# One list of 32 query tiles for both batches of an attention stage, with its stages rebuilt

**Profile.** The page is one execution under the profiler, slowest core; times in us unless marked ns, Lnnn a source line. Parts: engine busy times, 40 slices in busy tenths (PEclk is TensorE's granted clock), DMA queues, the critical chain, the costliest instruction groups (busy, mean ns, idle before and its releaser), DMA issues.

```text
span 1864.0 us, 26868 instructions
## 1 busy us (share of the span) xinstructions
PE 1741.3 (93%) x8530; PEld 1457.1 (78%) x8530; DVE 1291.2 (69%) x2360; ACT 1041.9 (56%) x2056; POOL 968.8 (52%) x1615
## 2 busy tenths in 40 slices
PE   5789956899959999999999999999999999999998
PEld 4679845688848888888888888888888888888886
DVE  3778756788776666666666667876666666666676
ACT  2567634677555555555555555655555555555553
POOL 4332115322462554848375485936566484846653
PEclk7999978999979999999999999999999999999999
DMA  4000000000030211112121211122221111211101
GB/s 117 24 18 24 16 14 12 24 18 13 9 63 19 50 35 35 46 30 58 22 52 34 35 46 28 41 57 79 87 72 34 35 46 34 57 23 46 35 12 57
DMA packets 92013, 72.57 MB, mean 39 GB/s; under 512 B 10976, under 2 KB 90080, under 8 KB 91872
## 3 DMA queue, kind: packets, MB, share of 16 engines
q1 hardware_dynamic: 91872, 70.85, 15.1%
HBM read 62.32 MB, written 8.52 MB: 38 GB/s over the span
## 4 chain that ended last, share of the span: by engine, by line
PE 69%; DVE 1%; issue 1%; ACT 0%; DVEq 0%; ACTq 0%
PE score_ps L1122 11%; PE score_ps L1124 11%; PE score_ps L1123 11%; PE tr_ps L1159 6%; PE tr_ps L1157 6%; PE tr_ps L1158 6%; PE o_ps L1157 3%; PE o_ps L1159 3%; PE m_ps L1157 3%; PE o_ps L1158 3%; PE m_ps L1158 3%; PE m_ps L1159 3%; PE score_ps L1169 0%; DVE h_lo L1333 0%; DVE y_sb L1356 0%
## 5 line engine op out<-in xcount | busy, mean ns | idle before, releaser
L1264 ACT ACTIVATE g_sb<-c_sb,b_cols 128x512 f32<-128x512 f32 x384 | 276.2, 719 | 401.7 <-DVE c_sb L1434 296.4
L1333 DVE TENSOR_TENSOR h_lo<-g_sb,h_hi 128x512 fp32r<-128x512 f32 x512 | 390.3, 783 | 101.3 <-ACT h_hi L1268 101.3
L1122 PE MATMUL score_ps<-t_hi,w_hi 128*128 128x512 f32 x896 | 352.5, 393 | 9.7 <-DVE t_lo L1322 3.1
L1124 PE MATMUL score_ps<-t_hi,w_lo 128*128 128x512 f32 x896 | 349.8, 390 | 0.0
L1123 PE MATMUL score_ps<-t_lo,w_hi 128*128 128x512 f32 x896 | 349.8, 390 | 0.0
L1509 POOL TENSOR_TENSOR h2f<-h2f,y_sb 128x256 f32<-128x256 f32 x216 | 201.6, 968 | 284.8 <-DVE y_sb L1356 284.8
L1268 ACT ACTIVATE h_hi<-c_sb,b_cols 128x512 fp32r<-128x512 f32 x384 | 272.1, 709 | 0.0
L1122 PEld LDWEIGHTS score_ps<-t_hi,w_hi 128*128 128x128 f32 x896 | 168.8, 188 | 49.4 <-ACT p_u L1294 5.0
L1159 PE MATMUL tr_ps<-h_lo,w_both 128*128 128x512 f32 x512 | 199.3, 389 | 0.0
L1157 PE MATMUL tr_ps<-h_hi,w_both 128*128 128x512 f32 x512 | 199.2, 389 | 0.0
L1158 PE MATMUL tr_ps<-h_hi,w_both 128*128 128x512 f32 x512 | 199.2, 389 | 0.0
(11 more groups left out here) (194 smaller groups left out, 4043.6 us busy)
## 6 DMA issues: line engine op xcount, KB each, us to landing
w_raw<-w_dram SPq DMA_DIRECT2D x128, 256.0 KB, 3.0
g_rows<-gates_scratch SPq DMA_DIRECT2D x32, 512.0 KB, 8.7
x_sb<-x_dram SPq DMA_DIRECT2D x32, 128.0 KB, 2.2
x_scratch<-x_sb SPq DMA_DIRECT2D x32, 128.0 KB, 1.7
t_sums<-x_scratch SPq DMA_DIRECT2D x4, 512.0 KB, 3.5
out_dram<-t_sums SPq DMA_DIRECT2D x4, 512.0 KB, 3.3
h2f<-x_scratch SPq DMA_DIRECT2D x4, 512.0 KB, 3.7
probs_even<-wmod_dram SPq DMA_DIRECT2D x4, 256.0 KB, 4.1
```

Source lines behind the costliest of these rows:

```text
L1122: nc.tensor.matmul(bank, hi, t_hi[p][:, b_, :], start=start, stop=False, skip_group_check=True)
L1124: nc.tensor.matmul(bank, lo, t_hi[p][:, b_, :], start=False, stop=stop, skip_group_check=True).then_inc(pe_prod, 1)
L1264: nc.scalar.activation(g_sb[:, m % 2, :], source, ACT.Gelu_apprx_tanh, bias=bias).then_inc(act_g, 1)
L1333: nc.vector.tensor_tensor(h_lo[:, m % RING, :], g_sb[:, m % 2, :], h_hi[:, m % RING, :].bitcast(F32), ALU.subtract).then_inc(dve_lo, 1)
```

**Old kernel.**

| | before |
|---|---|
| median of 3 runs | 1868.62 us |
| the profiled execution's own time | 1865.78 us |
| its span | 1864.0 us |
| TensorE (PE) busy | 1741.3 us, 93% |
| VectorE (DVE) busy | 1291.2 us, 69% |
| ScalarE (ACT) busy | 1041.9 us, 56% |
| GpSimd (POOL) busy | 968.8 us, 52% |
| granted TensorE clock, mean | 0.974 |

**Reference program.**

```python
mod = (silu(c) @ wmod).reshape(B, 6, 1, -1)          # B = 2, D = 256
sa, ca, ga, sb, cb, gb = (mod[:, i] for i in range(6))
# ga and gb: sign kept, size at least 0.25
h = layernorm(x) * (1 + ca) + sa                     # x: 2 x 2048 x 256
q, k, v = h @ Wq.T (2 heads of 128), h @ Wk.T, h @ Wv.T   # one key and value head
q, k = apply_rope(q), apply_rope(k)
w = softmax(causal(q @ k.T / sqrt(128)))
x = x + ga * ((w @ v) @ Wo.T)
h = layernorm(x) * (1 + cb) + sb
gate = softmax(h @ Wg + bg); thr = sigmoid(h @ Wt + bt) * 0.125
w = (gate - thr) * (gate - thr >= 0); w = w / sum(w)
x = x + gb * sum over 8 experts of w[e] * (gelu(h @ W1[e] + b1[e]) @ W2[e] + b2[e])
```

**Patch.** All 32 tiles of both batches stand in one list (`SEQ`) and the scheduler orders them all at once; there is no wait between batches. `LEAD` is 16, so the tiles of the second batch follow those of the first. Keys and values of both batches are kept at once; those of the first lie where the mixture's weights will be loaded, and that load waits for the last tile of batch 0. The scores get two banks in place of four, transposes three, projections two. VectorE's maximum pass also copies the negated scores to SBUF, and one exponential per head works there in place. Probabilities, V, attention output and Wo stay fp32, with one matmul where there were three. The first norm is applied and scaled on GpSimd, four tiles ahead; gate logits are made for eight tiles at once.

The core of the diff (the lists of stages, their estimated lengths and the start are left out):

```diff
-XS = 6
-PT_SLOTS = 3
+LEAD = 16
+AHEAD, BEHIND = 4, 2
+XS, QS, PBUF, PT_SLOTS, SUM_SLOTS = 8, 4, 2, 4, 4
+S_BANKS, T_BANKS, M_BANKS = 2, 3, 2
+def tile_order():
+    order = [(0, t) for t in range(LEAD)]
+    for t in range(NT - LEAD):
+        order += [(1, t), (0, LEAD + t)]
+    return order + [(1, t) for t in range(NT - LEAD, NT)]
+SEQ = tile_order()
...
-                for b in range(B):
-                    for stage in ORDER["PE"]:
+                for stage in ORDER["PE"]:
...
-                            was = t if h else t - 1
-                            if ok(was) and chunk < chunks_of(was):
-                                pe.wait_ge(*done(act_E, b, "E", was, (1 - h) * 4 + chunk))
+                        n = AT[stage] - 1
+                        if n >= S_BANKS:
+                            pe.wait_ge(dve_M, n + 1 - S_BANKS)
...
-                                nc.tensor.matmul(o, v_hi[:, j, :], pT_hi[:, slot, r], start=(j == 0), stop=False)
-                                nc.tensor.matmul(o, v_hi[:, j, :], pT_lo[:, slot, r], start=False, stop=False)
-                                last = nc.tensor.matmul(o, v_lo[:, j, :], pT_hi[:, slot, r], start=False,
-                                                        stop=(j == t))
+                            last = nc.tensor.matmul(o_ps[:, 0:NH * P], v_sb[BATCH[i]][:, j, :], pT[:, slot, r],
+                                                    start=(j == 0), stop=(j == TIME[i]))
...
-                            nc.vector.reduce_max(top[:, h, chunk:chunk + 1], score_ps[:, chunk, 0:w],
-                                                 axis=AX_X).then_inc(dve_M, 1)
+                        nc.vector.tensor_scalar(probs[i % PBUF][:, h, chunk * 512:chunk * 512 + w],
+                                                score_bank(stage)[:, 0:w], -1.0, HUGE, ALU.mult, ALU.min,
+                                                accum_out=top[:, i % 2, h, chunk:chunk + 1]).then_inc(dve_M, 1)
...
-                            nc.vector.tensor_tensor(pT_lo[:, slot, 0:n], tr_ps[:, T_BANK[kind, t, g], 0:n],
-                                                    pT_hi[:, slot, 0:n].bitcast(F32),
-                                                    ALU.subtract).then_inc(dve_T, 1)
...
-                            nc.scalar.activation(probs[t % 2][:, h, chunk * 512:chunk * 512 + w],
-                                                 score_ps[:, chunk, 0:w], ACT.Exp,
-                                                 bias=neg[:, h:h + 1], scale=SCALE,
-                                                 accum_out=sums[:, t % 4, h, chunk:chunk + 1]).then_inc(act_E, 1)
+                        p = probs[i % PBUF][:, g, 0:(TIME[i] + 1) * P]
+                        nc.scalar.activation(p, p, ACT.Exp, bias=bias, scale=-1.0,
+                                             accum_out=sums[:, i % SUM_SLOTS, g:g + 1]).then_inc(act_E, 1)
...
+                        nc.gpsimd.tensor_scalar(xa[:, i % 2, :], x_sb[:, i % XS, :], mv[:, s % 2, 0, 0:1],
+                                                rstd[:, s % 2, 0:1], ALU.subtract, ALU.mult).then_inc(pool_xa, 1)
+                        pool.wait_ge(*made(1))
+                        nc.gpsimd.tensor_tensor(xa[:, i % 2, :], xa[:, i % 2, :], rows[:, BATCH[i], 1, :],
+                                                ALU.mult).then_inc(pool_xa, 1)
+                        pool.wait_ge(*made(2))
+                        nc.gpsimd.tensor_tensor(xa[:, i % 2, :], xa[:, i % 2, :], rows[:, BATCH[i], 0, :],
+                                                ALU.add).then_inc(pool_xa, 1)
...
-                    batch_end(pool, b)
```

More of the change, by code:

```diff
@@ L26 @@
 EPS = 1e-5
-XS = 6
-PT_SLOTS = 3
+HUGE = 3.0e38
 NG = E + 1
@@ L31 @@
 GT = NT // 2
[L32 to L33 removed]
+HALVES = TILES // GT
 PAIRS = 2
@@ new lines @@
+AHEAD, BEHIND = 4, 2
+XS, QS, PBUF, PT_SLOTS, SUM_SLOTS = 8, 4, 2, 4, 4
+S_BANKS, T_BANKS, M_BANKS = 2, 3, 2
+G1_STEPS, G2_STEPS, WO_STEPS = 2, 12, 5
+def tile_order():
[4 more added lines that the diff above has]
+SEQ = tile_order()
+POS = {bt: i for i, bt in enumerate(SEQ)}
+BATCH = [b for b, _ in SEQ]
+TIME = [t for _, t in SEQ]
+HALF_ENDS = [POS[u // 2, u % 2 * GT + GT - 1] for u in range(HALVES)]
@@ new lines, with ok, groups_of, blocks_of @@
+HALF_ORDER = sorted(range(HALVES), key=lambda u: HALF_ENDS[u])
+PRE = (("rows", 0), ("cols", 0), ("gates", 0), ("rows", 1), ("gates", 1))
+def ok(i):
+    return 0 <= i < TILES
+def groups_of(i):
+    return (TIME[i] + 2) // 2
+def blocks_of(i, g):
+    return range(2 * g, min(2 * g + 2, TIME[i] + 1))
+def chunks_of(i):
+    return TIME[i] // 4 + 1
+def width_of(i, chunk):
+    return min(512, (TIME[i] + 1) * P - chunk * 512)
+def stages_by_kind():
+    kinds = {k: [(k, i, 0) for i in range(TILES)]
+             for k in ("xa", "aT", "xb", "bT", "qkv", "rope", "rotT", "O", "Y")}
+    kinds.update({k: [(k, s, 0) for s in range(-AHEAD, TILES + BEHIND)] for k in ("norm", "rstd")})
+    kinds["pre"] = [("pre", n, 0) for n in range(len(PRE))]
+    kinds["wq"] = [("wq", 0, 0)]
+    kinds["wo"] = [("wo", b, 0) for b in range(B)]
+    kinds.update({k: [(k, n, 0) for n in range(HALVES)] for k in ("gate", "G1", "G2")})
+    for k in ("S", "M"):
+        kinds[k] = [(k, i, 4 * h + c) for i in range(TILES) for h in range(NH) for c in range(chunks_of(i))]
+    kinds["N"] = [("N", i, h) for i in range(TILES) for h in range(NH) if chunks_of(i) > 1]
+    kinds["E"] = [("E", i, h) for i in range(TILES) for h in range(NH)]
@@ L92, in parts_of @@
-    if kind == "M":
-        return [("DVE", 65 + 1.04 * w, [("S", t, g, "PE")])]
+    kind, i, g = stage
+    if kind == "pre":
+        what, b = PRE[i]
+        late = what == "gates"
+        if what == "cols":
+            return [("PE", 2000, [("silu", 0, 0, "DVE"), ("wmod", 1, 0, "SP")]), ("DVE", 700, [("pre", i, 0, "PE")])]
+        return [("PE", 1750, [("silu", 0, 0, "DVE"), ("wmod", int(late), 0, "SP")]),
+                ("ACT", 600, [("pre", i, 0, "PE")]) if late else ("DVE", 900, [("pre", i, 0, "PE")])]
@@ new lines, in parts_of @@
+    if kind == "rstd":
+        return [("POOL", 1050, [("norm", i, 0, "ACT")])]
+    if kind == "xa":
+        return [("POOL", 2000, [("rstd", i - AHEAD, 0, "POOL"), ("aT", i - 2, 0, "PE"),
+                                ("pre", PRE.index(("rows", BATCH[i])), 0, "DVE")])]
+    if kind == "xb":
+        return [("POOL", 430, [("rstd", i + BEHIND, 0, "POOL"), ("bT", i - 2, 0, "PE")])]
+    if kind == "aT":
+        return [("PE", 218, [("xa", i, 0, "POOL")]),
+                ("ACT", 390, [("aT", i, 0, "PE"), ("qkv", i - 1, 0, "PE")]),
+                ("DVE", 425, [("aT", i, 0, "ACT")])]
@@ L99, in parts_of @@
     if kind == "T":
[L100 to L103, removed]
+        n, before = len(blocks_of(i, g)), AT[stage] - 1 - PT_SLOTS
+        after = [("PV", *STAGES["T"][before][1:], "PE")] if before >= 0 else []
+        return [("PE", 218 * n, [("E", i, 1, "ACT")]), ("ACT", 180 + 212 * n, [("T", i, g, "PE")] + after)]
@@ L165, in order_stages, with reader_of @@
+PASS_ON = {"PE": 260, "ACT": 120, "DVE": 120, "POOL": 130, "SP": 0}
+T_READER = {"T": "ACT", "aT": "DVE", "bT": "ACT"}
+M_READER = {"qkv": "ACT", "Y": "DVE", "rotT": "DVE", "gate": "DVE"}
+def reader_of(stage):
+    kind, i, _ = stage
+    if kind == "pre":
+        return "ACT" if PRE[i][0] == "gates" else "DVE"
+    return T_READER[kind] if kind in T_READER else M_READER[kind]
 def order_stages(patience):
-    queues, ends, free, orders = {}, {}, {}, {}
+    queues, free, orders = {}, {}, {}
+    ends = dict(LOADED)
@@ L180, in order_stages @@
+    turn = {"T": 0, "M": 0}
+    data_ready = {}
     while heads:
         best = None
[L182 to L197, removed]
+        for (engine, kind), n in heads.items():
+            stage, length, after = queues[engine, kind][n]
+            if (engine, kind, n) not in data_ready:
+                if any(x[:4] not in ends for x in after):
+                    continue
+                data_ready[engine, kind, n] = max(
+                    [0.0] + [ends[x[:4]] + (PASS_ON[x[3]] if x[3] != engine else 70 * (engine != "PE"))
+                             + (x[4] if len(x) > 4 else 0) for x in after])
+            start = max(free[engine], data_ready[engine, kind, n])
+            banks = None
+            if engine == "PE":
+                banks = "T" if kind in T_READER else "M" if kind in M_READER or kind == "pre" else None
+            if banks:
+                was = last_in[banks][turn[banks] % len(last_in[banks])]
+                if was:
+                    if (*was, reader_of(was)) not in ends:
+                        continue
+                    start = max(start, ends[(*was, reader_of(was))] + 120)
@@ L198, in order_stages @@
             rank = (start + patience[engine].get(kind, 0), start)
             if best is None or rank < best[0]:
-                best = (rank, engine, kind, stage, start, length, bank)
```

(202 more changed lines are left out.)

954 lines of the change are left out of this document (406 added, 548 removed).

**Outcome.** New time over old: 0.9645, so faster.

The kernel takes 1802.13 us after the change (four runs, 1801.38 to 1802.81) against 1868.44 before: a ratio of 0.9645, 95% interval 0.9629 to 0.9662, or 66 us less.

What follows compares the result with a forecast made beforehand. TensorE was taken to limit attention only where tiles are long, with the mixture unchanged. Attention 526 - 38 - 38 + 18 = 468, mixture 1338, and 5 us between span and time: about 1811 us, range 1784 to 1840.

Steps and rivals of the forecast that it cites:

- The restart goes, 38 us: Attention, start of the second batch: its small steps run under the first batch's long tiles, removing about 38 of 40 us idle.
- Shorter waits in each tile, 38 us, less 18 for the fp32 product, 20 net: Attention tiles, both batches: no halves split on VectorE and more transpose and projection banks save 38 us; fp32 product costs 18.
- The fp32 product costs 18 us: Attention's product with V: one fp32 matmul, about 0.42 us per key block against 0.35 for three; 272 blocks cost 18 us more.
- Two score banks stall TensorE, 1885 us: Attention scores, strongest opposite case: VectorE's pass holds two banks, stalling TensorE 0.5 us on 160 chunks; about 1885 us; slower 0.05.
- 5 us between span and time: Whole kernel: 5 us added between the profile's span and the measured time.

**Why the prediction was right, and where its sum was off.**

The prediction, 1811 us with a range of 1784 to 1840, held: 1802 us. Its outline held too: all of the gain lies in attention (64.4 us), the mixture took 1338.0 us before and after, and what went is TensorE's idle time there (107 to 36 us) and not its busy time. The main cause of the 66 us, stated outright: about 38 come from the rebuilt stages, in whose tiles TensorE idles less; about 28 come from the one list, in which the second batch starts under the first. With the batches kept apart in both kernels, TensorE's idle time in the tiles of both batches is 41 us before and 14 rebuilt. Half of those 41 us (20.5) were waits for VectorE's subtractions that make low halves, and these are gone.

- **"The restart goes, 38 us."** Right in kind, too large. With a full stop between the batches put back into the rebuilt kernel it took 1830.3 us, 28 more. A weaker wait, which let the second batch's norms run ahead and held only its projections, cost 14. The trace shows why the 49 us by which the gap shrinks (51.8 to 2.9 us) are not the gain: the work that fills it has to be done somewhere, and the first batch's tiles take 197 us with it among them and 179 without. And the first 12.8 of the 51.8 us were the first batch's own end, its last tile's second norm and gates, not the restart. I priced the idle time of the restart; I should have taken off what the tiles before it then carry.
- **"Shorter waits in each tile, 38 us, less 18 for the fp32 product, 20 net."** The kind was right, the size too small, and the 38 was a guess worked out from no row. With both kernels stopping between batches, the rebuilt one is 38 us faster net (1868 to 1830), nearly all in the tiles: 202 and 203 us per batch before, 179 and 192 rebuilt. Of these 34 us, 27 are TensorE's idle time (41 to 14) and 6 its busy time. What the low halves of P and of the attention output cost could have been read from the table of TensorE's waits before (us in total, times, longest; between 0 and 522 us):

```profile
PE tr_ps L544 <- DVE pT_lo L771: 7.8, 12, 1.3
PE o_ps L576 <- DVE o_lo L777: 5.3, 8, 0.9
PE m_ps L599 <- DVE o_lo L777: 2.9, 4, 0.9
PE tr_ps L619 <- DVE pT_lo L771: 2.8, 4, 0.8
PE o_ps L561 <- DVE pT_lo L771: 1.7, 2, 0.8
```

P's low half made TensorE wait 12.3 us, but only 1.7 of them for the product with V; 10.6 were waits for a transpose bank that the subtraction still read. The attention output's low half made it wait 8.2. With P's subtraction put back into the rebuilt kernel, and each list otherwise unchanged, it took 1829 us where it took 1794 without, 35 us, 30 of them direct waits. That is an upper price, as that order was made for a kernel without the split; the waits before, in an order made with it, are the nearer measure of what went.
- **"The fp32 product costs 18 us."** The length was right: 0.43 us per key block, 0.42 expected; in the timeline of TensorE in the kernel after, the next matmuls start 0.87 us after two blocks (x4):

```profile
217.03 1.03 PE L636 MATMUL bank<-pT,v 128*128 128x256 f32 x4
217.90 0.60 PE L623 MATMUL bank<-ident_sb,probs 128*128 128x128 f32 x4
```

But the halving from 0.80 was not read from a row: in the stretch of those 6.39 us the profile's column of the granted clock says 1.00, and 0.50 only from about 15 us on. And 272 blocks at 0.07 us are 19 us, not 18. The price did not come true: with three fp32r matmuls of 0.35 us per block in the unchanged order, low halves left out, the kernel took 8 us less, where the shorter product alone would save 22 (272 blocks, 0.08 us each). TensorE then waited longer for GpSimd's normalised tiles (16.4 us, 11.9 with the fp32 product). So of work taken from TensorE, which waits at many places here, only a part came back.
- **"Two score banks stall TensorE, 1885 us."** The way to the other side didn't come (its own terms, 160 times 0.5 us on 1811, would give 1891). VectorE's pass over 512 scores takes 689 ns where the plain maximum took 687, though it also writes them out; an 83 ns read of the accumulator follows it. TensorE hardly waits for a score bank: its weight loads did so for 1.0 us in all. With four score banks, two for transposes and one for projections, as before, the rebuilt kernel was slower, 1855 us. Some 15 of these 53 us are direct waits for the one projection bank; how much of the rest is the order, which was made anew, stays open.
- **Not foreseen: the tail.** From the last tile's output to the mixture it takes 22 us, 13 before. Gate logits are now made for eight tiles at once, and the last eight come when all else is over. The timeline of TensorE in the kernel after:

```profile
450.11 6.97 PE L648 MATMUL bank<-wgt_sb,h2f 128*128 128x9 f32 x32 [0.99 <-ACT h2f L763]
```

and in the kernel before:

```profile
520.24 0.99 PE L576 MATMUL o_ps<-wgt_sb,h2f 128*128 128x9 f32 x4 [0.99 <-ACT h2f L707]
```

The last gate product takes 7 us in place of 1, both at a granted clock of about 0.5.

In sum: 28 in place of 38 for the list, 38 in place of 20 for the tiles, and 2.5 in place of 5 us between span and time. The errors of the two large terms have opposite signs, 10 too much and 18 too little, so that the total came out only 9 us better than forecast is in part luck.

What stays open: how the 38 us of the tiles divide between split, banks and order. The prices measured singly (35 for the split, 53 for the banks with a new order, 15 between two orders of the same work) add up to far more than the whole, so they can't be added. The scheduler's rules and priorities changed along with the stages, and no run has the old stages in one list or under the new scheduler; that part of the 38 us, or of the 28, is a better order and not leaner work is not excluded.

**What to carry to other kernels.**

The gap in a trace between two phases is a ceiling for what overlapping them gives: take off what the neighbouring work grows by when it takes the filling in, here 18 of 44 us. A step off the busiest engine that stands between two of that engine's steps (here 0.65 us of VectorE between transpose and product) costs by where it stands and by the banks that it holds, not by how busy its engine is: 35 us put into lists made without it, 12 us of waits in lists made with it. Look for such hand-offs, and for whom they hold up, before counting matmul time. And where lists are made ahead of time by estimated lengths, test an edit in the unchanged order too, or the price of a new order is booked as the price of the edit.

**What the runs showed of the hardware that I had not expected.**

TensorE's busy time isn't its work. The rebuilt kernel with PSUM banks shared out as before, and its lists made anew for that, has the same matmuls as the kernel after, and its attention stage shows 450.9 us of busy TensorE, 25.8 more, at nearly the same granted clock (0.95 and 0.96). Why isn't shown. Windows of that run, and of the kernel after:

```profile
0.00:515.82 515.82, 450.90 (x2344) 372.27 (x2345) 236.43 (x839) 253.12 (x619) 243.12 (x418) 0.95 0.09 26
```

```profile
0.00:461.56 461.56, 425.12 (x2345) 361.06 (x2345) 243.21 (x840) 255.42 (x619) 244.67 (x418) 0.96 0.10 29
```

The Trainium skill, "Perfetto Trace Analysis", section "Identifying the Most-Contended Engine", says that matmul busy time is not a good measure of how close a kernel is to the roofline, and names MFU (matmul work done over the peak) and weight loads' busy share in its place; the trace agrees in part: the weight loads' busy time moved less, by 11.2 us, but it moved too.

GpSimd took longer for one full operand with two per-partition scalars (1255 ns) than for two full operands (736 ns). Groups of the kernel after (line, engine, operation, shapes, count, busy us, mean ns):

```profile
L1045 POOL TENSOR_SCALAR xa<-x_sb,mv,rstd 128x256 f32<-128x256 f32 x32 | 40.2, 1255 | 3.5 <-POOL rstd L1034 0.9
L1048 POOL TENSOR_TENSOR xa<-xa,rows 128x256 f32<-128x256 f32 x32 | 23.6, 736 | 2.7
```

VectorE did the first of these steps, with the same shape and scalars, in 462 to 542 ns before. The first norm takes the first of the two shown and two of the second in a row, 2.7 us a tile, and it is what TensorE now waits for longest (11.9 us).
